# Splitting the last projection of a two-layer graph network into three float32r products

## The chip, the cores and the metric

The kernel runs on one core of one Trainium2 chip. The metric is the device time of one execution in microseconds, the median over several executions. The engines are PE (the tensor engine, which runs matmuls and transposes; PEld is its weight load), DVE (the vector engine), ACT (the scalar engine), POOL (GpSimd) and SP, which here only starts transfers.

## The reference

Two graph layers follow each other on 50000 nodes of 256 features, each with a residual and a layer norm. The first (graph attention, 8 heads) gives x1. The change touches the second alone:

```
x1  = layernorm(x + gat_layer(x, edges, ...))
h   = x1 @ Wc                                   # Wc is 256 x 256
out = segment_sum(h[row] * norm, col) + bc      # 25000 edges and a loop at each node
y   = layernorm(x1 + out)
```

The kernel moves the aggregation in front of the product: it aggregates rows of x1 first, and multiplies the aggregated rows by Wc in its last stage.

## The kernel before

Five stages run one after the other, and each ends with all engines together: edge scores (0 to 561 us of the profile), preparation of weights and segment coefficients (to 668 us), the attention rows of the edges (to 1849 us), the first layer over all nodes (to 2645 us), the edge rows of the second layer (to 2918 us) and, last, the second layer over all nodes (2918 to 3507 us). Below, "the second stage" is the preparation, "the third stage" is the first layer over all nodes, "the fourth stage" the edge rows of the second layer, and "the last stage" the second layer over all nodes.

The last stage goes over 392 tiles of 128 nodes, in 98 blocks of four (`TB = 4`). Buffers for blocks have four slots (`SL = 4`), and a loop body spans `U = 16` tiles. For a tile:

1. SP loads the block's x1 rows into `x1in`; ACT fills the block's slots of `gin_e` with defaults (line 1488), and POOL then gathers four times by index, once for a tile (line 1458).
2. DVE forms `mix` = x1 times a factor plus the gathered row (line 1535).
3. PE transposes the two 128-column halves of `mix` into bank 0 or 1 (line 1471).
4. ACT copies the transposed tile from the bank to `rt_e` (line 1502).
5. PE multiplies it by `wc`, two float32 matmuls into bank 2 to 5 (line 1479), and adds the bias with one bfloat16 matmul of three rows of ones and three rows of parts of bc (line 1481).
6. DVE adds x1 from the bank to give `y_e` (line 1543), takes statistics (lines 1547 and 1553), and for each block a reciprocal (1559), the shift (1565) and the next indices (1526). ACT takes the square root (1509) and writes the normalised rows (1516), and SP stores them.

The order on every engine is written out by `pipeline(engine, units, unroll, depth, steps)`. At turn T each step (lag, fn) handles tile T - lag, in the order of the list, so an engine's queue is fixed and every instruction waits in place for its semaphore. The three lists of the last stage stand in the diff.

With `IDX_AHEAD_E = 12`, DVE adds the residual of a tile four turns behind its mix. `mix` has four slots, so the mix of tile g waits for the transposes of tile g - 4.

The third stage is built like the last one but already splits its operands. There PE transposes two tiles into one bank, ACT copies the pair (512 columns) to a float32r buffer, DVE subtracts that from the bank to get the low part (lines 1209 and 1225, one instruction of 128x512 for each pair), and PE runs three float32r matmuls in place of one float32 matmul (lines 1104 to 1106 and 1126 to 1128). It does this twice for each tile, for two projections. `of_pair` gives the slots of such a pair, `RT = 8` is the number of tiles in the buffer, and `PU = 8` counts the pairs of a loop body.

In the second stage POOL works down a linked chain (lines 527 to 555) of which lines 544 to 548 split bc into three bfloat16 rows, and SP copies the three rows to `bc_parts` (line 501).

Of the kernel before, what the change touches and what calls it, by code (L numbers as in the profile page):

```python
# [6 lines left out]
FP32 = mybir.dt.float32  # L7
# [7 lines left out]
P = 128  # L15
# [64 lines left out]
def build(nc, x, edge_index_cols, edge_dst_cols, edge_next_cols, dst_runs, edge_attr_t,  # L80
# [13 lines left out]
    with ctx:  # L94
        def sb(name, shape, dt=FP32, stack=ctx):
            return stack.enter_context(nc.sbuf_tensor(name, shape, dt))
# [3 lines left out]
        def sem(name):  # L100
            used.append(nc.alloc_semaphore(name))
            return used[-1]
# [19 lines left out]
        out_bias = sb("out_bias", [P, D])  # L122
        bc_parts = sb("bc_parts", [3, D], BF16)
        ones3 = sb("ones3", [3, P], BF16)
        v_diff = sb("v_diff", [P, A, 2 * H])
# [50 lines left out]
        with ExitStack() as ph:  # L176
# [34 lines left out]
            with nc.Block() as block:  # L211
                @block.gpsimd
                def _(pool):
                    nc.gpsimd.memset(ident[:, :], 0.0).then_inc(s_const, 1)
                    nc.gpsimd.memset(one[:, :], 1.0).then_inc(s_const, 1)
                    nc.gpsimd.memset(eps_col[:, :], EPS).then_inc(s_const, 1)
                    nc.gpsimd.memset(ones3[:, :], 1.0).then_inc(s_const, 1)
                    hold(pool, s_const, 4, pool_gate)
                    nc.gpsimd.affine_select(out=ident[:, :], in_=ident[:, :], compare_op=ALU.not_equal, fill=1.0,
                                            base=0, pattern=[[-1, P]], channel_multiplier=1).then_inc(s_const, 1)  # L220
                    hold(pool, s_idx, 16, pool_gate)

                    def gather(b, s, q):

                        hold(pool, a_diff, b + 1 - SL, pool_gate)
                        hold(pool, a_xps, b + 1 - SL, pool_gate)
                        hold(pool, a_idx, b + 1, pool_gate)
                        for t in range(TB):
                            for rows, c in ((xs, t), (xd, TB + t)):
                                nc.gpsimd.indirect_dma_start(  # L230
                                    out=rows[:, s, t, :], out_offset=None, in_=x[:, :],
                                    in_offset=bass.IndirectOffsetOnAxis(ap=idx[:, s, c:c + 1], axis=0),
                                    bounds_check=N - 1, oob_is_err=False).then_inc(a_rows[s], 16)
                    pipeline(pool, EB, SL, SL, [(0, gather)])
                    nc.gpsimd.iota(edge_ids[:, :], pattern=[[P, ET]], base=0, channel_multiplier=1)
# [197 lines left out]
        with s_ph as ph:  # L433
# [32 lines left out]
            bc_one = sb("bc_one", [1, D], stack=ph)  # L466
            bc_rest = sb("bc_rest", [1, D], stack=ph)
            bc_16 = sb("bc_16", [1, 3, D], BF16, stack=ph)
            GRP = [(j, min(4, CT - j)) for j in range(0, CT, 4)]
# [10 lines left out]
            with nc.Block() as block:  # L480
                @block.sync
                def _(sp):
# [16 lines left out]
                    hold(sp, s_bc, 1, sp_gate)  # L499
                    for i in range(3):  # L500
                        sp.dma_start(bc_parts[i:i + 1, :], bc_16[:, i, :]).then_inc(s_bc_put, 16)
                    hold(sp, s_bc_put, 48, sp_gate)
                    hold(sp, s_same_out, 16, sp_gate)
# [3 lines left out]
                def _(pool):  # L507
# [35 lines left out]

                    link(nc.gpsimd.tensor_copy(bc_16[:, 0, :], bc_one[:, :]))
                    link(nc.gpsimd.tensor_tensor(bc_rest[:, :], bc_one[:, :], bc_16[:, 0, :], ALU.subtract))
                    link(nc.gpsimd.tensor_copy(bc_16[:, 1, :], bc_rest[:, :]))
                    link(nc.gpsimd.tensor_tensor(bc_rest[:, :], bc_rest[:, :], bc_16[:, 1, :], ALU.subtract))
                    nc.gpsimd.tensor_copy(bc_16[:, 2, :], bc_rest[:, :]).then_inc(s_bc, 1)

# [855 lines left out]
        e_rt = sem("e_rt")  # L1405
        e_rt_sb = sem("e_rt_sb")
        e_o = sem("e_o")
# [8 lines left out]
        with ExitStack() as ph:  # L1416
# [4 lines left out]
            mix = sb("mix", [P, 4, D], stack=ph)  # L1421
            rt = sb("rt_e", [P, 4, A, P], stack=ph)
            y = sb("y_e", [P, SL, TB, D], stack=ph)
# [6 lines left out]
            with nc.Block() as block:  # L1430
# [34 lines left out]
                @block.tensor  # L1465
                def _(pe):
                    def transpose(g, r, q):
                        pe.wait_ge(e_mix, g + 1)
                        wait_reuse(pe, e_rt_sb, g - 1)
                        for a in range(A):  # L1470
                            last = nc.tensor.transpose(bank[r % 2][:, a * P:(a + 1) * P], mix[:, r % 4, a * P:(a + 1) * P],  # L1471
                                                       ident[:, :])
                        last.then_inc(e_rt, 1)

                    def project(g, r, q):
                        pe.wait_ge(e_rt_sb, g + 1)
                        wait_reuse(pe, e_y, g - 3)
                        for a in range(A):
                            nc.tensor.matmul(bank[2 + r % 4][:, 0:D], rt[:, r % 4, a, :], wc[:, a, :], start=a == 0, stop=False)  # L1479

                        last = nc.tensor.matmul(bank[2 + r % 4][:, 0:D], ones3[:, :], bc_parts[:, :], start=False, stop=True)  # L1481
                        last.then_inc(e_o, 1)
                    pipeline(pe, NT, U, 2, [(0, transpose), (2, project)])

                @block.scalar
                def _(act):
# [12 lines left out]
                    def evacuate(g, r, q):  # L1499
                        act.wait_ge(e_rt, g + 1)  # L1500
                        wait_reuse(act, e_o, g - 3)
                        nc.scalar.activation(rt[:, r % 4, :, :], bank[r % 2][:, 0:D].rearrange("p (a e) -> p a e", a=A), ACT.Copy
                                             ).then_inc(e_rt_sb, 1)

# [6 lines left out]
                    def finish(g, r, q):  # L1511
                        s, t = r // TB, r % TB
                        if t == 0:
# [3 lines left out]
                                             scale=rstd[:, s, t:t + 1]).then_inc(e_fin, 1)  # L1517
                    pipeline(act, NT, U, U, [(0, evacuate), (7, std), (1, refill_used), (13, finish)])

                @block.vector  # L1520
                def _(dve):
# [7 lines left out]
                    def mix_rows(g, r, q):  # L1529
                        s, t = r // TB, r % TB  # L1530
                        if t == 0:
# [3 lines left out]
                        nc.vector.scalar_tensor_tensor(mix[:, r % 4, :], xin[:, s, t, :], gin[:, s, t, D:D + 1],  # L1535
                                                       gin[:, s, t, 0:D], ALU.mult, ALU.add).then_inc(e_mix, 1)

                    def add_residual(g, r, q):
# [22 lines left out]
                    def shifts(g, r, q):  # L1561
                        if r % TB == TB - 1:
# [3 lines left out]
                                                           ALU.mult, ALU.mult).then_inc(e_shift, 1)  # L1566
                    pipeline(dve, NT, U, U, [(IDX_AHEAD_E, mix_rows), (IDX_AHEAD_E + 4, add_residual), (IDX_AHEAD_E + 5, stats),
                                             (IDX_AHEAD_E + 6, aggregate), (IDX_AHEAD_E + 8, scale), (IDX_AHEAD_E + 9, shifts),
                                             (0, indices)])
# [42 lines left out]
```

## Time and profile before

| what | value |
|---|---|
| median of three runs | 3501.94 us (3500.21 to 3508.02) |
| the profiled execution's own time | 3508.72 us |
| its span, from the first to the last instruction | 3506.9 us |
| busy in the span: PE, PEld | 3075.1 us (88%), 2391.3 us (68%) |
| busy in the span: DVE, ACT, POOL | 2575.8, 1726.4, 2209.8 us |
| mean granted clock of TensorE | 0.93 of full |

An engine's busy time is the union of its instructions' spans. Matmuls are pipelined, so that a busy PE can still have room; an instruction's length is longer than its distance to the next one where two overlap. "Idle before" is the time an engine stood still ahead of an instruction, with what released it behind the arrow. PEclk is the clock granted to TensorE, as a share of its full 2.4 GHz; the lower level, 0.5, is 1.2 GHz.

### The profile page before, as it was taken

To read this page: it belongs to the slowest core of one execution; us is meant where nothing else is said; L and a number is where in the kernel's file an instruction comes from. 1 tells how busy PE (TensorE), PEld (TensorE's weight loads), DVE (VectorE), ACT (ScalarE), POOL (GpSimd) and SP (SyncE) were. 2 spreads that over 40 slices of the span, in tenths; PEclk is the share of its full clock that TensorE was granted. 3 is DMA by queue.
4 is the path that set the end of the run, shared out by engine and by line. 5 is a ranking of instruction groups with operands and counts; after the bars stand their busy time and mean duration, and the time that the engine had idled before them with its cause. 6 is when DMAs were issued, how large, how long until landed. Compare 5 with 4: busy or idle time off the path is not lost. (4 is left out here: it accounts for less than half of the span.)

```text
span 3506.9 us, 68639 instructions
## 1 busy us (share of the span) xinstructions
PE 3075.1 (88%) x16716; PEld 2391.3 (68%) x16716; DVE 2575.8 (73%) x6371; ACT 1726.4 (49%) x3945; POOL 2209.8 (63%) x2174
## 2 busy tenths in 40 slices
PE   4888783499999999999987999999994557999998
PEld 1333331388888888888877999999994554666665
DVE  4332335768777777777777999999994556888887
ACT  1222222122222222222226999999994555777777
POOL 7777775634334433433437888888876776777774
PEclk8988886699999999999998999999996768999999
DMA  5444442011111111111114555555546886776776
GB/s 158 157 156 154 151 157 77 27 35 43 54 53 52 44 54 53 46 51 53 54 41 123 166 162 159 163 167 162 159 137 187 230 231 175 221 217 215 221 218 194
DMA packets 266414, 453.89 MB, mean 129 GB/s; under 512 B 57704, under 2 KB 182602, under 8 KB 265974
## 3 DMA queue, kind: packets, MB, share of 16 engines
q1 hardware_dynamic: 193934, 334.36, 29.2%
q0 software_dynamic: 72128, 118.90, 13.5%
q8 instruction: 20, 0.33, 0.0%
q14 instruction: 36, 0.29, 0.0%
q10 hardware_dynamic: 296, 0.00, 0.0%
HBM read 332.66 MB, written 183.59 MB: 147 GB/s over the span
## 5 line engine op out<-in xcount | busy, mean ns | idle before, releaser
L834 DVE SCALAR_TENSOR_TENSOR acc<-bank,beta_cols_sb,acc 128x256 f32<-128x256 f32 x1176 | 506.1, 477 | 265.9 <-PE bank L897 262.5
L895 PE MATMUL bank<-w_hi,hi 128*128 128x512 f32 x1568 | 614.9, 392 | 15.6 <-POOL lo L766 15.6
L896 PE MATMUL bank<-w_lo,hi 128*128 128x512 f32 x1568 | 610.9, 390 | 0.0
L897 PE MATMUL bank<-w_hi,lo 128*128 128x512 f32 x1568 | 610.8, 390 | 0.0
L1458 POOL DMA_INDIRECT gin_e<-gcn_tab,lidx_e x392 | 402.4, 1027 | 157.1 <-issue 136.1
L766 POOL TENSOR_TENSOR lo<-dt,hi 128x1024 fp32r<-128x1024 f32 x49 | 117.2, 2393 | 593.6 <-ACT hi L800 580.5
L807 ACT ACTIVATE acc<-bank,beta_cols_sb 128x256 f32<-128x256 f32 x392 | 164.8, 474 | 655.6 <-PE bank L897 641.6
L1063 POOL DMA_INDIRECT gin<-gat_tab,lidx x392 | 396.6, 1012 | 108.3 <-issue 101.4
L1479 PE MATMUL bank<-wc,rt_e 128*128 128x256 f32 x1568 | 404.3, 380 | 0.0
L895 PEld LDWEIGHTS bank<-w_hi,hi 128*128 128x128 f32 x1568 | 294.8, 188 | 75.4 <-issue 15.8
L897 PEld LDWEIGHTS bank<-w_hi,lo 128*128 128x128 f32 x1568 | 294.8, 188 | 61.4
L896 PEld LDWEIGHTS bank<-w_lo,hi 128*128 128x128 f32 x1568 | 295.0, 188 | 59.6
L316 DVE TENSOR_TENSOR df<-xs,xd 128x1024 f32<-128x1024 f32 x49 | 60.0, 1224 | 324.6 <-DMA xd<-in_x,idx 324.6
L1479 PEld LDWEIGHTS bank<-wc,rt_e 128*128 128x128 f32 x1568 | 267.9, 191 | 20.5
L1104 PE MATMUL bank<-m_hi,xt_hi 128*128 128x258 f32 x784 | 259.0, 330 | 3.0 <-DVE res L1219 3.0
L1126 PE MATMUL bank<-cwo_hi,rt_hi 128*128 128x256 f32 x784 | 253.5, 323 | 1.0 <-DVE y L1241 1.0
L776 POOL DMA_INDIRECT last_of<-note x196 | 194.1, 990 | 88.3 <-issue 46.7
L1186 ACT ACTIVATE xo<-y,shift,rstd 128x256 f32<-128x256 f32 x392 | 231.2, 593 | 31.4 <-DVE shift L1265 31.3
L230 POOL DMA_INDIRECT xd<-in_x,idx x196 | 207.4, 1058 | 59.7 <-issue 59.4
L230 POOL DMA_INDIRECT xs<-in_x,idx x196 | 201.5, 1028 | 68.5 <-issue 58.2
L1302 POOL DMA_INDIRECT xr<-x_tab,idx_d x196 | 195.8, 999 | 72.5 <-issue 56.1
L1071 POOL TENSOR_TENSOR xb<-xin,out_bias 128x1024 f32<-128x1024 f32 x98 | 235.8, 2406 | 2.1
(228 smaller groups left out, 8022.8 us busy)
## 6 DMA issues: line engine op xcount, KB each, us to landing
x_tab<-xo SPq DMA_DIRECT2D x98, 520.0 KB, 4.6
xin<-in_x SPq DMA_DIRECT2D x98, 512.0 KB
x1in<-x_tab SPq DMA_DIRECT2D x98, 512.0 KB
out_x<-xo_e SPq DMA_DIRECT2D x98, 512.0 KB, 2.8
gat_tab<-grow SPq DMA_DIRECT2D x49, 520.0 KB, 3.7
gcn_tab<-trow SPq DMA_DIRECT2D x49, 520.0 KB
diff_t<-d_t SPq DMA_DIRECT2D x49, 512.0 KB, 3.2
dt<-diff_t SPq DMA_DIRECT2D x49, 512.0 KB, 4.1
```

The costliest lines, as they stand in the source:

```text
L230: nc.gpsimd.indirect_dma_start(out=rows[:, s, t, :], out_offset=None, in_=x[:, :], in_offset=bass.IndirectOffsetOnAxis(ap=idx[:, s, c:c + ...
L834: nc.vector.scalar_tensor_tensor(acc[:, t % 2, h, :], bank[n][:, h * D:(h + 1) * D], beta_cols_sb[:, 2 * n + h, bass.ds(u, 1)], acc[:, t % ...
L895: nc.tensor.matmul(bank[n][:, :], hi[:, s, a, e], w_hi[:, a, w], start=a == 0, stop=False)
L896: nc.tensor.matmul(bank[n][:, :], hi[:, s, a, e], w_lo[:, a, w], start=False, stop=False)
L897: last = nc.tensor.matmul(bank[n][:, :], lo[:, s, a, e], w_hi[:, a, w], start=False, stop=a == A - 1)
L1063: nc.gpsimd.indirect_dma_start(out=gin[:, s, t, :], out_offset=None, in_=gat_tab[:, :], in_offset=bass.IndirectOffsetOnAxis(ap=lidx[:, s, ...
L1071: nc.gpsimd.tensor_tensor(xb[:, s, :, :], xin[:, s, :, :], out_bias[:, :].unsqueeze(1).to_broadcast([P, TB, D]), ALU.add).then_inc(c_xb, 1)
L1104: nc.tensor.matmul(to, xt_hi[:, r % XT, a, :], m1_hi[:, a, :], start=a == 0, stop=False)
L1126: nc.tensor.matmul(to, rt_hi[:, r % RT, a, :], cwo_hi[:, a, :], start=a == 0, stop=False)
L1186: nc.scalar.activation(xo[:, s, t, 0:D], y[:, s, t, :], ACT.Identity, bias=shift[:, s, t:t + 1], scale=rstd2[:, s, t:t + 1]).then_inc(c_fi ...
L1458: nc.gpsimd.indirect_dma_start(out=gin[:, s, t, :], out_offset=None, in_=gcn_tab[:, :], in_offset=bass.IndirectOffsetOnAxis(ap=lidx[:, s, ...
L1479: nc.tensor.matmul(bank[2 + r % 4][:, 0:D], rt[:, r % 4, a, :], wc[:, a, :], start=a == 0, stop=False)
```

## The change

The last stage splits its operands as the third stage does.

- `wc` is split into `wc_hi` and `wc_lo` by two DVE instructions at the start of the last stage, ahead of the first indices.
- PE transposes two tiles into one bank of 512 columns. ACT evacuates the pair in one instruction to `rt_hi_e` (float32r), and DVE makes `rt_lo_e` with one subtraction over the pair (the new `mix_low`).
- Each of the two float32 matmuls of a tile becomes three float32r matmuls. The bias matmul has two float32r rows in place of three bfloat16 rows.
- PE's `project` lies four turns behind the transposes, not two. On DVE the addition and all that follows lie two turns later, and so do ACT's square root and its last step.
- In the second stage POOL's five instructions on bc become three, and SP's three copies become two.

```diff
-bc_parts = sb("bc_parts", [3, D], BF16)
-ones3 = sb("ones3", [3, P], BF16)
+bc_parts = sb("bc_parts", [2, D], FP32R)
+ones2_f = sb("ones2_f", [2, P])
+ones2 = sb("ones2", [2, P], FP32R)
...
-    bc_rest = sb("bc_rest", [1, D], stack=ph)
-    bc_16 = sb("bc_16", [1, 3, D], BF16, stack=ph)
+    bc_pair = sb("bc_pair", [1, 2, D], FP32R, stack=ph)
...
-            for i in range(3):
-                sp.dma_start(bc_parts[i:i + 1, :], bc_16[:, i, :]).then_inc(s_bc_put, 16)
-            hold(sp, s_bc_put, 48, sp_gate)
+            for i in range(2):
+                sp.dma_start(bc_parts[i:i + 1, :].bitcast(FP32), bc_pair[:, i, :].bitcast(FP32)).then_inc(s_bc_put, 16)
+            hold(sp, s_bc_put, 32, sp_gate)
...
-            link(nc.gpsimd.tensor_copy(bc_16[:, 0, :], bc_one[:, :]))
-            link(nc.gpsimd.tensor_tensor(bc_rest[:, :], bc_one[:, :], bc_16[:, 0, :], ALU.subtract))
-            link(nc.gpsimd.tensor_copy(bc_16[:, 1, :], bc_rest[:, :]))
-            link(nc.gpsimd.tensor_tensor(bc_rest[:, :], bc_rest[:, :], bc_16[:, 1, :], ALU.subtract))
-            nc.gpsimd.tensor_copy(bc_16[:, 2, :], bc_rest[:, :]).then_inc(s_bc, 1)
+            link(nc.gpsimd.tensor_copy(ones2[:, :], ones2_f[:, :]))
+            link(nc.gpsimd.tensor_copy(bc_pair[:, 0, :], bc_one[:, :]))
+            nc.gpsimd.tensor_tensor(bc_pair[:, 1, :], bc_one[:, :], bc_pair[:, 0, :].bitcast(FP32), ALU.subtract
+                                    ).then_inc(s_bc, 1)
...
-    rt = sb("rt_e", [P, 4, A, P], stack=ph)
+    rt_hi = sb("rt_hi_e", [P, RT, A, P], FP32R, stack=ph)
+    rt_lo = sb("rt_lo_e", [P, RT, A, P], FP32R, stack=ph)
+    wc_hi = sb("wc_hi", [P, A, D], FP32R, stack=ph)
+    wc_lo = sb("wc_lo", [P, A, D], FP32R, stack=ph)
...
             def transpose(g, r, q):
                 pe.wait_ge(e_mix, g + 1)
-                wait_reuse(pe, e_rt_sb, g - 1)
+                if r % 2 == 0:
+                    wait_reuse(pe, e_rt_lo, PU * q + r // 2 - 1)
                 for a in range(A):
-                    last = nc.tensor.transpose(bank[r % 2][:, a * P:(a + 1) * P], mix[:, r % 4, a * P:(a + 1) * P],
+                    at = r % 2 * D + a * P
+                    last = nc.tensor.transpose(bank[r // 2 % 2][:, at:at + P], mix[:, r % 4, a * P:(a + 1) * P],
                                                ident[:, :])
                 last.then_inc(e_rt, 1)
 
             def project(g, r, q):
-                pe.wait_ge(e_rt_sb, g + 1)
+                if r % 2 == 0:
+                    pe.wait_ge(e_rt_hi, PU * q + r // 2 + 1)
+                    pe.wait_ge(e_rt_lo, PU * q + r // 2 + 1)
+                if isinstance(g, int):
+                    pe.wait_ge(e_wsplit, 2)
                 wait_reuse(pe, e_y, g - 3)
                 for a in range(A):
-                    nc.tensor.matmul(bank[2 + r % 4][:, 0:D], rt[:, r % 4, a, :], wc[:, a, :], start=a == 0, stop=False)
-
-                last = nc.tensor.matmul(bank[2 + r % 4][:, 0:D], ones3[:, :], bc_parts[:, :], start=False, stop=True)
+                    to = bank[2 + r % 4][:, 0:D]
+                    nc.tensor.matmul(to, rt_hi[:, r % RT, a, :], wc_hi[:, a, :], start=a == 0, stop=False)
+                    nc.tensor.matmul(to, rt_hi[:, r % RT, a, :], wc_lo[:, a, :], start=False, stop=False)
+                    nc.tensor.matmul(to, rt_lo[:, r % RT, a, :], wc_hi[:, a, :], start=False, stop=False)
+
+                last = nc.tensor.matmul(bank[2 + r % 4][:, 0:D], ones2[:, :], bc_parts[:, :], start=False, stop=True)
                 last.then_inc(e_o, 1)
-            pipeline(pe, NT, U, 2, [(0, transpose), (2, project)])
+            pipeline(pe, NT, U, 2, [(0, transpose), (4, project)])
...
             def evacuate(g, r, q):
-                act.wait_ge(e_rt, g + 1)
-                wait_reuse(act, e_o, g - 3)
-                nc.scalar.activation(rt[:, r % 4, :, :], bank[r % 2][:, 0:D].rearrange("p (a e) -> p a e", a=A), ACT.Copy
-                                     ).then_inc(e_rt_sb, 1)
+                if r % 2 == 1:
+                    act.wait_ge(e_rt, g + 1)
+                    wait_reuse(act, e_o, g + 1 - RT)
+                    nc.scalar.activation(of_pair(rt_hi, r, RT), bank[r // 2 % 2][:, :], ACT.Copy).then_inc(e_rt_hi, 1)
...
-            pipeline(act, NT, U, U, [(0, evacuate), (7, std), (1, refill_used), (13, finish)])
+            pipeline(act, NT, U, U, [(0, evacuate), (9, std), (1, refill_used), (15, finish)])
...
+            def mix_low(g, r, q):
+                if r % 2 == 1:
+                    dve.wait_ge(e_rt_hi, PU * q + r // 2 + 1)
+                    nc.vector.tensor_tensor(of_pair(rt_lo, r, RT), bank[r // 2 % 2][:, :],
+                                            of_pair(rt_hi, r, RT).bitcast(FP32), ALU.subtract).then_inc(e_rt_lo, 1)
...
-            pipeline(dve, NT, U, U, [(IDX_AHEAD_E, mix_rows), (IDX_AHEAD_E + 4, add_residual), (IDX_AHEAD_E + 5, stats),
-                                     (IDX_AHEAD_E + 6, aggregate), (IDX_AHEAD_E + 8, scale), (IDX_AHEAD_E + 9, shifts),
+            nc.vector.tensor_copy(wc_hi[:, :, :], wc[:, :, :]).then_inc(e_wsplit, 1)
+            dve.wait_ge(e_wsplit, 1)
+            nc.vector.tensor_tensor(wc_lo[:, :, :], wc[:, :, :], wc_hi[:, :, :].bitcast(FP32), ALU.subtract
+                                    ).then_inc(e_wsplit, 1)
+            pipeline(dve, NT, U, U, [(IDX_AHEAD_E, mix_rows), (IDX_AHEAD_E + 2, mix_low),
+                                     (IDX_AHEAD_E + 6, add_residual), (IDX_AHEAD_E + 7, stats),
+                                     (IDX_AHEAD_E + 8, aggregate), (IDX_AHEAD_E + 10, scale), (IDX_AHEAD_E + 11, shifts),
                                      (0, indices)])
```

## Rows read from the trace of the kernel before

**Rows 1.** The chain that ended last, 2900 to 3507 us: its shares by line.

```profile
by line: PE bank L1479 55.7%; PE bank L1471 23.6%; PE bank L1481 13.5%; issue 1.2%; POOL gin_e L1458 0.5%; DMA gin_e<-gcn_tab,lidx_e 0.5%; ACT xo_e L1516 0.5%; ACT gin_e L1488 0.2%; POOL fill_e L1450 0.2%; DVE st_e L1547 0.1%; DVE mix L1535
```

**Rows 2.** Busy time by stretch: third stage, fourth stage, last stage. Columns stand in the first line.

```profile
core 0: us, PE busy (x) PEld busy (x) DVE busy (x) ACT busy (x) POOL busy (x), PEclk, DMA share, GB/s
2000.00:2600.00 600.00, 600.00 (x4930) 580.38 (x4929) 600.00 (x1849) 574.77 (x1463) 516.14 (x540) 1.00 0.51 163
2700.00:2850.00 150.00, 88.44 (x464) 79.00 (x464) 83.86 (x147) 78.38 (x176) 114.95 (x116) 0.69 0.89 230
2940.00:3480.00 540.00, 540.00 (x2619) 352.08 (x2618) 478.78 (x1775) 419.95 (x930) 388.33 (x378) 1.00 0.71 217
```

**Rows 3.** Timeline of PE in the last stage: start, length, operation.

```profile
3301.29 0.44 PE L1471 MATMUL bank<-ident,mix 128*128 128x128 f32 x2
3301.56 1.03 PE L1479 MATMUL bank<-wc,rt_e 128*128 128x256 f32 x4
...
3302.73 0.44 PE L1471 MATMUL bank<-ident,mix 128*128 128x128 f32 x2
```

**Rows 4.** Timeline of VectorE in the last stage.

```profile
3304.29 0.13 DVE L1565 SCALAR_TENSOR_TENSOR shift_e<-mv_e,rstd_e 128x4 f32<-128x4 f32 x1
...
3304.41 0.47 DVE L1535 SCALAR_TENSOR_TENSOR mix<-x1in,gin_e 128x256 f32<-128x256 f32 x1
...
3306.68 0.45 DVE L1535 SCALAR_TENSOR_TENSOR mix<-x1in,gin_e 128x256 f32<-128x256 f32 x1
...
3331.25 0.18 DVE L1559 RECIPROCAL rstd_e<-rstd_e 128x4 f32<-128x4 f32 x1
3331.42 0.48 DVE L1535 SCALAR_TENSOR_TENSOR mix<-x1in,gin_e 128x256 f32<-128x256 f32 x1
```

**Rows 5.** Waits, 2940 to 3480 us: total us, times, longest.

```profile
ACT rt_e L1502 <- PE bank L1471: 119.4, 277, 1.1
DVE y_e L1543 <- PE bank L1481: 32.4, 144, 0.2
```

**Rows 6.** First and last addition of the last stage, with their count.

```profile
L1543 DVE TENSOR_TENSOR y_e<-x1in,bank x392: 404/421/422, 2934.3 to 3497.5; 128x256 f32<-128x256 f32 x196
```

**Rows 7.** Timeline of PE in the third stage.

```profile
2001.04 0.38 PE L1093 MATMUL bank<-ident,xin 128*128 128x128 f32 x2
...
2001.38 0.28 PE L1105 MATMUL bank<-m_lo,xt_hi 128*128 128x258 f32 x1
...
2002.92 0.38 PE L1093 MATMUL bank<-ident,xin 128*128 128x128 f32 x2
```

**Rows 8.** Timeline of VectorE in the third stage, and line 1241 counted over 600 us.

```profile
2006.24 0.68 DVE L1225 TENSOR_TENSOR rt_lo<-bank,rt_hi 128x512 fp32r<-128x512 f32 x1
2006.85 0.47 DVE L1241 SCALAR_TENSOR_TENSOR y<-bank,rstd,xb 128x256 f32<-128x256 f32 x1
...
2007.65 0.65 DVE L1209 TENSOR_TENSOR xt_lo<-bank,xt_hi 128x512 fp32r<-128x512 f32 x1
2008.23 0.40 DVE L1219 TENSOR_TENSOR res<-gin,bank 128x257 f32<-128x257 f32 x1
...
2000.00:2600.00 600.00, 144.63 (x308) 1.00 0.51 163
```

**Rows 9.** Groups of instructions, 2940 to 3480 us: busy us, mean ns, idle before.

```profile
L1458 POOL DMA_INDIRECT gin_e<-gcn_tab,lidx_e x378 | 388.4, 1027 | 151.2 <-issue 132.1 <-ACT gin_e L1488 19.1
...
L1502 ACT ACTIVATE rt_e<-bank 128x256 f32<-128x256 f32 x374 | 142.5, 381 | 120.5 <-PE bank L1471 119.4 <-issue 0.9
```

**Rows 10.** Timeline of PE in the fourth stage, eight transposes at each clock level.

```profile
2742.38 1.06 PE L1367 MATMUL bank<-ident,scaled 128*128 128x128 f32 x8 [1.58 <-DVE pfx_d L1327]
...
2753.64 1.94 PE L1367 MATMUL bank<-ident,scaled 128*128 128x128 f32 x8 [3.71 <-DVE pfx_d L1327]
```

**Rows 11.** Timeline of POOL in the second stage.

```profile
649.83 0.39 POOL L548 CAST bc<-bc_rest 1x256 bf16<-1x256 f32 x1
651.92 3.38 POOL L552 TENSOR_TENSOR cwo<-wg,means 128x256 f32<-128x256 f32 x2 [1.70 <-ACT means L577]
```

More of the change, by code:

```diff
@@ L216, in _ @@
                     nc.gpsimd.memset(eps_col[:, :], EPS).then_inc(s_const, 1)
-                    nc.gpsimd.memset(ones3[:, :], 1.0).then_inc(s_const, 1)
+                    nc.gpsimd.memset(ones2_f[:, :], 1.0).then_inc(s_const, 1)
                     hold(pool, s_const, 4, pool_gate)
@@ L1405, in build @@
         e_rt = sem("e_rt")
-        e_rt_sb = sem("e_rt_sb")
+        e_rt_hi = sem("e_rt_hi")
+        e_rt_lo = sem("e_rt_lo")
+        e_wsplit = sem("e_wsplit")
         e_o = sem("e_o")
```

## The prediction

> **What bounds the kernel now.** I read the chain that ended last for the last stage first. PE's three lines hold 93% of it [rows 1], and by stretch PE is busy 540 of 540 us there, with DVE at 479, ACT at 420 and POOL at 388 [rows 2]. The reader is to see that no other engine is full, so the stage runs at PE's pace. PE's timeline gives that pace: the transposes of one tile start at 3301.29 and those of the next at 3302.73, 1.44 us, of which the two transposes take 0.27 us to the next start and the float32 passes and the bias the rest [rows 3]. The two waits that matter agree: ACT and DVE both wait for PE [rows 5]. From the first to the last addition of the stage there are 391 intervals in 3497.5 - 2934.3 = 563.2 us, 1.440 us each [rows 6]. That is the number that the change must move.
>
> Then I looked at the next engine, DVE, since the change gives it work. Its busy share (479 of 540) overstates its load, since an instruction's last 0.07 us or so overlaps the next one when that is not waiting (0.65 us long, 0.58 us to the next start) [rows 8]; I take distances between starts where it ran without a wait. Two whole tiles (mix, addition, two statistics) lie between the mixes at 3304.41 and 3306.68, 2.27 us [rows 4]. So four tiles take 4.54 us; shift and indices add 3304.41 - 3304.29 = 0.12 us and the reciprocal 3331.42 - 3331.25 = 0.17 us for each block. A block costs DVE 4.83 us, 1.21 us for a tile. DVE thus has 1.44 - 1.21 = 0.23 us for each tile to spare, or 0.46 us for a pair.
>
> **The change, part by part.**
>
> PE. The third stage shows the new mix of operations: a turn of four transposes and twelve float32r matmuls from 2001.04 to 2002.92, 1.88 us; two transposes and the first matmul behind them take 2001.38 - 2001.04 = 0.34 us [rows 7]. With m for a matmul, 2 x 0.34 + 10m = 1.88, so m = 0.12 us and a pair of transposes 0.22 us. A tile of the new last stage has two transposes and six matmuls, 0.94 us. No row has a float32r matmul of two rows. It costs at least nothing, and at most a float32 pass of as many columns, 1.03 / 4 = 0.26 us [rows 3]; I take 0.12 us, since it is nearest to the other float32r matmuls. PE: 1.06 us a tile (0.94 to 1.20), 0.38 us less than now. PE is no longer the bound.
>
> DVE. The new subtraction reads 128x512 from a bank, as lines 1225 and 1209 do. From its start to the next one's it takes 2006.85 - 2006.24 = 0.61 us ahead of an instruction with a pointer operand, and 2008.23 - 2007.65 = 0.58 us ahead of a plain tensor_tensor [rows 8]. Here the addition, a plain one, follows it: 0.58 us, upper end 0.61. Two for each block: 4.83 + 1.16 = 5.99 us to 6.05 us. I take 6.02 us, 1.505 us a tile. That is more than the 0.46 us of slack for a pair can hold, by 0.12 us or more, so DVE becomes the bound and the stage gets longer: 391 x 1.505 = 588.5 us against 563.2 us, +25.3 us.
>
> Beside that row, the Trainium skill ("VectorE: DVE Perf Modes", section on the TRN2 errata) gives a Vector instruction that reads PSUM 120 cycles and one for each column at 0.96 GHz, which for 512 columns is 0.66 us. By that estimate a block would take 4.83 + 1.32 = 6.15 us and the stage 601 us, 13 us more than my sum; the trace has such lengths too (0.65 and 0.68 us) but shorter distances between starts, so I keep to the distances.
>
> Can a queue that is full at DVE run without bubbles? The third stage has this very structure, twice: DVE is busy 600 of 600 us and does 308 tiles in it [rows 2, 8], 1.95 us each, with two of these subtractions for a pair. So pairs, the evacuation by ACT ahead of the subtraction, and PE behind both need not open gaps. In the last stage's order, the subtraction of a pair stands two turns behind its second mix, that is behind about 3 us of other DVE work; what must happen in between is two transposes (0.22 us) and ACT's copy. ACT's copy of 256 columns is 0.381 us now [rows 9], so one of 512 is at most 0.76 us, and ACT, at 420 of 540 us now [rows 2], gets no more to do in all. PE's project needs the low part of a pair that DVE made one turn earlier, and the addition needs a project that PE did two turns earlier, 1.06 us of work against 3 us. So I cost the longer lags at nothing; they are hidden by DVE's own work.
>
> POOL and transfers. POOL does one gather for each tile, (388.4 + 132.1) / 378 = 1.38 us with its issue time [rows 9]. It is under 1.505, so it hides behind DVE. The transfers of a block's x1 rows are now released two additions later relative to the mix that needs them; about 7 turns of 1.5 us remain. No cost. The same loads move the same bytes, and their share of the queues (0.71 [rows 2]) can only fall.
>
> Start and end of the stage. The split of `wc` is two DVE instructions of 128x512 ahead of the first indices, at most 2 x 0.68 us [rows 8]; DVE then waits several microseconds for the first gathers, which wait for ACT's fills anyway: nothing, or 1.4 us if not hidden. The first addition comes behind two more mixes (0.47 us less the overlap, 0.40 us each [rows 4]) and one subtraction, +1.4 us. At the end six turns have no mix left, so they take 0.4 us less each than 1.505, -2.4 us. Together -1 us.
>
> The second stage. POOL loses two or so of its instructions on bc (0.39 us for one of them), but behind them it waits 1.70 us for ACT's means [rows 11], which come from PE. What is saved goes into that wait, as does SP's missing copy. Nothing; at most -1 us if the wait were to shrink with it.
>
> The sum: +25.3 - 1 = +24 us. It is made against the profiled span of 3506.9 us, which gives 3531 us, or 3533 us with the 1.8 us that lie around the span. The median of the runs, 3501.94 us, is 6.8 us below the profiled execution's own time; the difference carries over, so I predict 3526 us, +0.7%.
>
> **The rivals.**
>
> (a) Faster: the subtraction fits into DVE's slack. It would decide if it cost under 0.46 us for a pair. Then POOL's 1.38 us is the next floor: 391 x (1.38 - 1.44) = -24 us, 3478 us. For it speaks that DVE now waits 32.4 us for PE [rows 5] and is 61 us short of full. Against it, the rows at 0.58 and 0.61 us leave no room for 0.46. Between 0.44 and 0.50 us the change would show as nothing. Chance 5% faster, 5% within 0.2%.
>
> (b) Bubbles: the chain mix, transposes, copy, subtraction, project, addition has two more handovers, and if ACT is late DVE waits in place with the additions and the next mix queued behind it, for which PE and POOL then wait. ACT's long instruction order (a fill, a square root, a finishing step ahead of a copy) speaks for it; the third stage speaks against it. If half of a 0.38 us copy were exposed in each tile, +0.19 x 391 = +74 us, 3600 us. A quarter of that, 3545 us, is more likely. Chance 10% for over 10 us of it.
>
> (c) The clock. PE would stand idle 0.44 of every 1.5 us. Granted clock was 1.00 in the last and third stages, where PE is full, and 0.69 in the fourth, where PE is busy 88 of 150 us [rows 2]; eight transposes take 1.06 us at the full level and 1.94 us at the lower one [rows 10], behind idle times of 1.58 and 3.71 us. At the lower level PE needs 1.06 x 1.83 = 1.94 us a tile, is the bound again, and each such tile costs 0.43 us more: with half of the tiles, +85 us, 3611 us. Any share above nothing counts. Against it speaks that the new idle times are under 1 us each. Chance 5%.
> The Trainium skill ("TensorE: Matmul & The Clock Gate", section on the second failure mode, PSUM-queue depth-cycling) says that frequent short idles between groups of matmuls can make the clock swing between its levels, which is this rival.
>
> (d) The change doesn't do what it says, with PE staying at 1.44 us: PE at over 1.44 would need float32r matmuls of 0.17 us, which the third stage excludes at the full clock. Within (c).
>
> **How the numbers follow.** The forecast, DVE as the bound at 1.49 to 1.53 us a tile, has 75%; its own range is 3518 to 3537 us. The 80% range takes in 1.47 us (+11 us) below and a quarter of the bubbles and some start-up loss above, 1.60 us (+60 us): 3512 to 3562 us. Some 0.2% (7 us) is what a measurement of this kernel can tell from no change. Faster 5%, within it 5%, slower 90%.
>
> **What would show it.** In the changed kernel's profile: PE's line of the chain gives way to DVE's; DVE is busy nearly all of the last stage with no waits for PE, PE about 70%; 391 additions are 1.49 to 1.53 us apart; `rt_lo_e` instructions start 0.58 us ahead of the addition; granted clock still 1.00; the second stage ends at the same time. Waits of DVE for `rt_hi_e` would mean (b), a clock under 1.00 (c), and an addition less than 1.44 us behind the last one (a).

## The result: 0.33% slower, half of the forecast loss

The changed kernel takes 3510.5 us in the median (3507.14 to 3520.97, 8 runs), the kernel before 3499.74 us (3496.13 to 3508.02, 8 runs). The ratio is 1.0033, with a 95% interval from 1.0018 to 1.0048, that is +11.6 us (+6 to +17). I had forecast +24 us and a range that began at 3512 us; the time lies 1.5 us below it. The kernel before is 2.2 us faster in the median of these eight runs than in the three that the forecast stood on, which is more than that 1.5 us; the loss is half of the forecast one all the same. The direction and the engine were right, the size was not.

**The profile after.** The first view is the chain of the last stage, by line, which answers to [rows 1]:

```profile
by line: DVE st_e L1566 20.0%; DVE y_e L1562 19.3%; DVE rt_lo_e L1554 18.0%; issue 17.5%; DVE mix L1548 9.5%; DVE mv_e L1572 4.5%; DVEq L68 1.5%; DVEq L1553 1.1%; PE bank L1490 0.6%; PE bank L1494 0.6%; PE bank L1477 0.5%; DVEq L74 0.5%; DV
```

PE's three lines led there with 93%; now DVE's lines lead and PE's hold under 2%. The last stretch of [rows 2], in the changed kernel:

```profile
core 0: us, PE busy (x) PEld busy (x) DVE busy (x) ACT busy (x) POOL busy (x), PEclk, DMA share, GB/s
...
2940.00:3480.00 540.00, 527.32 (x3306) 416.07 (x3306) 540.00 (x1925) 394.27 (x735) 373.95 (x368) 1.00 0.66 215
```

In the last stage DVE is busy 540 of 540 us (479 before), and the granted clock is still 1.00. PE is at 527 us of 540, though, where I had expected about 70%. That is the first sign of a second wrong term. The waits of the stage (total us, times, longest) hold none of DVE's:

```profile
ACT rt_hi_e L1516 <- PE bank L1477: 142.6, 159, 1.4
...
POOL gin_e L1462 <- ACT gin_e L1501: 60.0, 63, 1.1
...
PE bank L1477 <- DVE mix L1548: 0.8, 5, 0.2
```

ACT waits for PE's transposes, POOL for ACT's fills, PE a little for the mix. Nobody holds DVE up, so its period is the sum of its own instructions. The count of additions, as in [rows 6]:

```profile
L1562 DVE TENSOR_TENSOR y_e<-x1in,bank x392: 376/403/421, 2922.1 to 3495.6; 128x256 f32<-128x256 f32 x196
```

3495.6 - 2922.1 = 573.5 us for 391 intervals, 1.467 us each, against 563.2 us before: +10.3 us. DVE's timeline over one block shows the period inside the stage (start, length):

```profile
3304.91 0.13 DVE L1578 RECIPROCAL rstd_e<-rstd_e 128x4 f32<-128x4 f32 x1
3304.97 0.44 DVE L1548 SCALAR_TENSOR_TENSOR mix<-x1in,gin_e 128x256 f32<-128x256 f32 x1
...
3306.09 0.18 DVE L1584 SCALAR_TENSOR_TENSOR shift_e<-mv_e,rstd_e 128x4 f32<-128x4 f32 x1
3306.20 0.47 DVE L1548 SCALAR_TENSOR_TENSOR mix<-x1in,gin_e 128x256 f32<-128x256 f32 x1
3306.59 0.68 DVE L1554 TENSOR_TENSOR rt_lo_e<-bank,rt_hi_e 128x512 fp32r<-128x512 f32 x1
3307.20 0.40 DVE L1562 TENSOR_TENSOR y_e<-x1in,bank 128x256 f32<-128x256 f32 x1
...
3309.06 0.13 DVE L1539 COPY lidx_e<-last_sb 128x4 int32 x1
3309.10 0.47 DVE L1548 SCALAR_TENSOR_TENSOR mix<-x1in,gin_e 128x256 f32<-128x256 f32 x1
...
3310.91 0.45 DVE L1548 SCALAR_TENSOR_TENSOR mix<-x1in,gin_e 128x256 f32<-128x256 f32 x1
```

The subtraction at 3306.59 stands 0.61 us ahead of the next start, the other one of the block 0.60 us. From the mix at 3304.97 to the one at 3310.91 a block takes 5.94 us, and over the four blocks from there to 3328.57 it takes 5.90 us on average, 1.475 us a tile. I had 6.02 us. The stage as a whole begins with DVE's first instruction, in the kernel before and in the changed one:

```profile
2918.62 0.97 DVE L1526 COPY lidx_e<-last_sb 128x4 int32<-128x4 int32 x3 [6.02 <-PEq L1295]
```

```profile
2903.89 1.21 DVE L1586 CAST wc_hi<-wc 128x512 fp32r<-128x512 f32 x1 [5.37 <-PEq L1294]
```

The stage takes 3506.9 - 2918.6 = 588.3 us before and 3505.0 - 2903.9 = 601.1 us after: +12.8 us. Of these, 2.5 us lie ahead of the first addition (15.7 us became 18.2 us; forecast +1.4), 10.3 us between the first and the last, and none behind the last (9.4 us in both). The profiled execution of the kernel before took 3508.72 us, about as much as the slowest of its runs, and spent 14.7 us more ahead of the last stage, in code that is all but the same; that is why its whole span is 1.9 us longer than the changed kernel's, and why the stage times and the medians are compared here and not the spans.

PE's timeline, the counterpart of [rows 3] and of [rows 7]:

```profile
3305.54 0.43 PE L1477 MATMUL bank<-ident,mix 128*128 128x128 f32 x2
3305.73 0.37 PE L1490 MATMUL bank<-wc_hi,rt_hi_e 128*128 128x256 f32 x1
...
3306.41 0.28 PE L1492 MATMUL bank<-wc_hi,rt_lo_e 128*128 128x256 f32 x1
3306.62 0.38 PE L1494 MATMUL bank<-bc_parts,ones 2*128 2x256 f32 x1
3306.93 0.44 PE L1477 MATMUL bank<-ident,mix 128*128 128x128 f32 x2
```

A turn in which PE does not wait takes 6.93 - 5.54 = 1.39 us, not 1.06. The bias matmul starts 0.21 us behind the last product, where the products stand 0.12 us apart, and the transposes start 0.31 us behind the bias.

In the second stage POOL's wait for ACT's means grew from 1.70 us [rows 11] to 2.95 us, as much as the chain ahead of it got shorter:

```profile
645.70 3.39 POOL L551 TENSOR_TENSOR cwo<-wg,means 128x256 f32<-128x256 f32 x2 [2.95 <-ACT means L576]
```

### The profile page after: what moved, and what is told of

It reads as the page before. It is cut to its first block and busy times, and to the rows that moved or that the text cites. A ratio compares the mean times of both kernels' runs of the same rounds, so it can differ in the third digit from the quotient of the medians.

```text
span 3505.0 us, 69883 instructions
## 1 busy us (share of the span) xinstructions
PE 3057.4 (87%) x17500; PEld 2464.7 (70%) x17500; DVE 2587.1 (74%) x6569; ACT 1689.9 (48%) x3749; POOL 2201.3 (63%) x2172
## 5 line engine op out<-in xcount | busy, mean ns | idle before, releaser
L1490 PE MATMUL bank<-wc_hi,rt_hi_e 128*128 128x256 f32 x784 | 254.6, 325 | 0.0
L1105 PE MATMUL bank<-m_hi,xt_lo 128*128 128x258 f32 x784 | 223.1, 285 | 0.0
```

The source lines that it names most:

```text
L1490: nc.tensor.matmul(to, rt_hi[:, r % RT, a, :], wc_hi[:, a, :], start=a == 0, stop=False)
```

## The experiments

Two things were to be told apart: whether DVE alone is the bound (and which of its terms was too large), and what the bias matmul costs PE.

**Doubling the suspected cost.** `low_twice` is the changed kernel with the subtraction done twice, once into a scratch tile.

```diff
+wait_reuse(dve, e_zero, PU * q + r // 2)
+nc.vector.tensor_tensor(zero_e[:, :], bank[r // 2 % 2][:, :],
+                        of_pair(rt_hi, r, RT).bitcast(FP32), ALU.subtract).then_inc(e_zero, 1)
 nc.vector.tensor_tensor(of_pair(rt_lo, r, RT), bank[r // 2 % 2][:, :],
                         of_pair(rt_hi, r, RT).bitcast(FP32), ALU.subtract).then_inc(e_rt_lo, 1)
```

> The changed kernel with a second, equal subtraction for each pair, written to a scratch tile. Theory, DVE is the bound: another 0.60 us a pair, 1.475 to 1.775 us a tile, 391 x 0.30 = +117 us against the changed kernel, about 3628 us. Rival, DVE has room left or hides part of it: less than +90 us. Rival, the clock falls when PE is idle more (1.39 us of work in 1.78 us): more than +117 us and a granted clock under 1.00 in the last stage.

Measured: 3627.6 us in one run. The stretch from 2940 to 3480 us and the additions:

```profile
2940.00:3480.00 540.00, 441.07 (x2753) 346.42 (x2752) 540.00 (x1756) 334.97 (x609) 326.97 (x310) 1.00 0.61 177
```

```profile
L1567 DVE TENSOR_TENSOR y_e<-x1in,bank x392: 374/400/422, 2929.2 to 3616.2; 128x256 f32<-128x256 f32 x196
```

The stage's additions span 687.0 us, 113.5 us more than in the changed kernel, for 196 extra instructions: 0.58 us each, where the timeline has 0.60 us from its start to the next. DVE is the bound, and a subtraction costs the distance between starts that I had taken for it. The clock did not fall with PE at 441 of 540 us.

**Taking the cost away.** `low64` narrows the subtraction to 64 of the 512 columns; the rest of `rt_lo_e` is filled with zeros once, at the start of the last stage, so that most of the low product is left out.

```diff
-nc.vector.tensor_tensor(of_pair(rt_lo, r, RT), bank[r // 2 % 2][:, :],
-                        of_pair(rt_hi, r, RT).bitcast(FP32), ALU.subtract).then_inc(e_rt_lo, 1)
+nc.vector.tensor_tensor(of_pair(rt_lo, r, RT)[:, 0:64], bank[r // 2 % 2][:, 0:64],
+                        of_pair(rt_hi, r, RT)[:, 0:64].bitcast(FP32), ALU.subtract).then_inc(e_rt_lo, 1)
...
+nc.vector.memset(zero_e[:, :], 0.0).then_inc(e_zero, 1)
+dve.wait_ge(e_zero, 1)
+for k in range(RT // 2):
+    nc.vector.tensor_copy(of_pair(rt_lo, 2 * k, RT), zero_e[:, :]).then_inc(e_zero, 1)
+dve.wait_ge(e_zero, 1 + RT // 2)
```

> The changed kernel with its low-part subtraction on DVE narrowed from 512 to 64 columns of the pair (rt_lo_e is filled with zeros once, so most of the low product is left out). Theory: DVE is the bound of the changed kernel at 1.475 us a tile, and PE is close behind at 1.39 us (its turn in the changed kernel's timeline between two starts where it did not wait). The subtraction loses about 448 columns, 0.47 us a pair, DVE falls to 1.24 us, PE becomes the bound at 1.39 us: 391 x (1.39 - 1.44) = -20 us against the kernel before, about 3480 us, and DVE waits for PE. Rival, the PE term as I predicted it (1.06 us): PE is not the bound, POOL's gathers are at 1.30 to 1.38 us, -23 to -55 us, and DVE waits for gathers. Second rival, DVE is not the bound: no change from the changed kernel, +11 us.

Measured: 3487.46 us against 3500.9 us, ratio 0.9957 (0.994 to 0.9973), -15 us. DVE now waits for PE, and the additions stand 544.4 / 391 = 1.392 us apart, PE's turn:

```profile
DVE y_e L1564 <- PE bank L1496: 23.0, 127, 0.2
```

```profile
L1564 DVE TENSOR_TENSOR y_e<-x1in,bank x392: 408/422/422, 2931.8 to 3476.2; 128x256 f32<-128x256 f32 x196
```

From the first to the last addition that is 563.2 - 544.4 = 18.8 us less than in the kernel before; filling `rt_lo_e` takes some 2 us of it back at the start of the stage. So the change, had DVE not become the bound, would have gained 15 to 19 us and not the 23 to 55 us of the rival, which takes PE's turn at 1.06 us.

**The bias matmul.** `low64_nobias` leaves it out of that kernel (bc is not added), and `before_nobias` leaves it out of the kernel before; the last product then closes the sum. The line that goes, in the first of the two:

```diff
-last = nc.tensor.matmul(bank[2 + r % 4][:, 0:D], ones2[:, :], bc_parts[:, :], start=False, stop=True)
```

> As the kernel with the narrowed subtraction, and in addition the float32r bias matmul of two rows is left out (bc is not added). Theory: that matmul costs PE about 0.4 us more than the 0.12 us of my prediction (0.21 us ahead of it and 0.31 us behind it), so without it PE needs about 0.95 us a tile and POOL is the bound at 1.30 to 1.38 us: -23 to -55 us against the kernel before, and 3 to 35 us faster than the kernel with the narrowed subtraction alone. Rival, the bias matmul costs 0.12 us: the two kernels take the same time.

> The kernel before without its bfloat16 bias matmul (bc is not added). Theory: PE is the bound before, and its bias matmul takes 0.21 us of the 1.44 us, so PE falls to 1.23 us and POOL becomes the bound at 1.30 to 1.38 us: -23 to -55 us. Rival, PE's float32 passes hide the bias: no change.

Measured: 3452.21 us, ratio 0.9865 (0.9849 to 0.9881), -47 us, and 3466.49 us, ratio 0.9903 (0.9887 to 0.992), -34 us. The additions and DVE's wait for gathers, first for `low64_nobias`, then for `before_nobias`:

```profile
L1563 DVE TENSOR_TENSOR y_e<-x1in,bank x392: 385/412/423, 2924.8 to 3435.8; 128x256 f32<-128x256 f32 x196
...
DVE mix L1549 <- DMA gin_e<-gcn_tab,lidx_e: 21.8, 34, 1.7
```

```profile
L1542 DVE TENSOR_TENSOR y_e<-x1in,bank x392: 396/414/423, 2931.6 to 3451.7; 128x256 f32<-128x256 f32 x196
...
DVE mix L1534 <- DMA gin_e<-gcn_tab,lidx_e: 50.7, 64, 1.8
```

The additions stand 511.0 / 391 = 1.307 us and 520.1 / 391 = 1.330 us apart, and the mix waits for gathers in both: POOL's pace of 1.30 us is the next floor. It lies below the 1.38 us that I had worked out for it, since part of what I counted as POOL's issue time was slack: in both timelines a gather mostly takes 1.00 us and the next one starts 0.30 us behind its end, where in the kernel before that gap is often longer, up to 2.1 us.

**The same matmul with all rows.** `before_bias128` keeps the result: `bc_parts` and `ones3` get 128 rows, of which the new ones of `bc_parts` are zero.

```diff
-bc_parts = sb("bc_parts", [3, D], BF16)
-ones3 = sb("ones3", [3, P], BF16)
+bc_parts = sb("bc_parts", [P, D], BF16)
+ones3 = sb("ones3", [P, P], BF16)
...
+link(nc.gpsimd.memset(bc_parts[:, :], 0.0))
```

> The kernel before with the bias matmul over all 128 rows (rows 3 to 127 of bc_parts are zero, all rows of ones3 are one), the same result. Theory A: the bias costs so much because PE changes between operands of 128 rows and of 3 rows; with 128 rows it costs about 0.11 us in place of 0.21, -20 to -40 us. Theory B: it is the price of a matmul of another type between float32 ones: no change, within 7 us.

Measured: 3461.83 us against 3500.9 us, ratio 0.9885 (0.9868 to 0.9901), -40 us. PE's turn and the additions:

```profile
3299.74 0.27 PE L1482 MATMUL bank<-bc_parts,ones 128*128 128x256 bf16 x1
3299.85 0.38 PE L1472 MATMUL bank<-ident,mix 128*128 128x128 f32 x2
3300.07 1.03 PE L1480 MATMUL bank<-wc,rt_e 128*128 128x256 f32 x4
3300.93 0.27 PE L1482 MATMUL bank<-bc_parts,ones 128*128 128x256 bf16 x1
3301.04 0.38 PE L1472 MATMUL bank<-ident,mix 128*128 128x128 f32 x2
...
L1544 DVE TENSOR_TENSOR y_e<-x1in,bank x392: 391/414/423, 2934.6 to 3453.7; 128x256 f32<-128x256 f32 x196
```

In the kernel before, the bias stands between the products and the transposes of [rows 3] like this:

```profile
3302.52 0.28 PE L1481 MATMUL bank<-bc_parts,ones 3*128 3x256 bf16 x1
```

There the bias starts 0.96 us behind the first product, the transposes 0.21 us behind the bias and the products 0.27 us behind the transposes; with 128 rows these are 0.86, 0.11 and 0.22 us, and the turn is 1.19 us in place of 1.44 us. The additions are 519.1 / 391 = 1.328 us apart, and DVE's mix waits for gathers (50.6 us from 2940 to 3480 us), so this is POOL's floor again. This is theory A, and it is a version that beats both kernels with the float32 products kept.

`before_bias64` and `before_bias32` give the matmul 64 and 32 rows.

> The kernel before with its bias matmul over 64 rows (3 with the parts of bc, the rest zero), the same result. With 3 rows the next transposes start 0.21 us behind the bias, with 128 rows 0.11 us. Theory A, any change of the row count between neighbouring matmuls costs PE the 0.1 us on either side: the bias of 64 rows still costs 0.21 us and the stage stays at 1.44 us a tile. Theory B, the cost shrinks with the rows: between 0.11 and 0.21 us.

> The same with 32 rows. Theory A: 0.21 us and no change against the kernel before, as with 64 rows. Theory B: nearer to 0.21 us than with 64 rows.

Measured: 3504.51 us and 3500.93 us, one run each, against 3494.87 us: no gain. With 64 rows the turn is still 3302.55 - 3301.11 = 1.44 us and the bias still takes 0.21 us to the next start; the timeline with 32 rows is the same:

```profile
3301.11 0.44 PE L1472 MATMUL bank<-ident,mix 128*128 128x128 f32 x2
...
3302.34 0.28 PE L1482 MATMUL bank<-bc_parts,ones 64*128 64x256 bf16 x1
3302.55 0.44 PE L1472 MATMUL bank<-ident,mix 128*128 128x128 f32 x2
```

So the cost does not shrink in proportion to the rows: of the four counts tried, 3, 32 and 64 rows pay the same, and 128 rows, as its neighbours have, pay 0.25 us a turn less.

**The same for the float32r bias.** `after_bias128` gives the changed kernel's bias 128 rows, and `low64_bias128` does so in the kernel with the narrowed subtraction.

```diff
-bc_parts = sb("bc_parts", [2, D], FP32R)
-ones2_f = sb("ones2_f", [2, P])
-ones2 = sb("ones2", [2, P], FP32R)
+bc_parts = sb("bc_parts", [P, D], FP32R)
+ones2_f = sb("ones2_f", [P, P])
+ones2 = sb("ones2", [P, P], FP32R)
...
+link(nc.gpsimd.tensor_scalar(head_b[:, :], bias_bc[:, 0:D], 0.0, None, ALU.mult))
+link(nc.gpsimd.tensor_copy(bc_parts[:, :], head_b[:, :]))
```

> The changed kernel with its float32r bias matmul over 128 rows (rows 2 to 127 of bc_parts zero, all rows of ones2 one), the same result. Theory: DVE alone is the bound, at 1.475 us a tile, so nothing changes against the changed kernel: +8 to +14 us against the kernel before, though PE's turn falls from 1.39 to about 1.07 us. Rival: PE's 1.39 us, so close to 1.475, still held DVE up now and then; then this kernel is some 5 to 15 us faster than the changed one.

> The narrowed subtraction (64 of 512 columns, most of the low product left out) together with the bias over 128 rows. Theory: the number of rows is what makes the bias dear (two rows cost PE 0.21 us ahead and 0.31 us behind, against 0.12 us), so PE falls to 1.07 us and POOL's gathers bind at 1.30 us, as in the kernel without a bias matmul: -45 to -52 us against the kernel before. Rival: the float32r matmul costs this whatever its rows; then it stays at -13 us, as with the narrowed subtraction alone.

Measured: 3514.75 us, ratio 1.004 (1.0026 to 1.0053), +14 us, as the changed kernel within the intervals; and 3452.11 us, ratio 0.9853 (0.9833 to 0.9873), -51 us. The stretch from 2940 to 3480 us and part of PE's timeline of `after_bias128`:

```profile
2940.00:3480.00 540.00, 441.71 (x3306) 393.15 (x3306) 540.00 (x1929) 393.45 (x733) 419.70 (x371) 1.00 0.70 213
...
3304.21 0.28 PE L1494 MATMUL bank<-wc_hi,rt_lo_e 128*128 128x256 f32 x1
3304.33 0.28 PE L1496 MATMUL bank<-bc_parts,ones 128*128 128x256 f32 x1
3304.45 0.38 PE L1479 MATMUL bank<-ident,mix 128*128 128x128 f32 x2
```

Products, bias and transposes follow each other at 0.12 us, PE falls from 527 to 442 us, DVE stays at 540, and the time doesn't move: PE's 1.39 us did not hold DVE up at all. In `low64_bias128`, where DVE is not the bound, the same edit frees 36 us (-15 became -51 us against the kernel before), and the additions are 509.4 / 391 = 1.303 us apart:

```profile
L1566 DVE TENSOR_TENSOR y_e<-x1in,bank x392: 389/411/426, 2932.6 to 3442.0; 128x256 f32<-128x256 f32 x196
```

**The reciprocal.** `stall_recip` puts DVE's reciprocal two turns earlier, right behind the statistics that ACT's square root needs.

```diff
-(IDX_AHEAD_E + 8, aggregate), (IDX_AHEAD_E + 10, scale), (IDX_AHEAD_E + 11, shifts),
+(IDX_AHEAD_E + 8, aggregate), (IDX_AHEAD_E + 8, scale), (IDX_AHEAD_E + 9, shifts),
```

> The changed kernel with DVE's reciprocal in the same turn as the last statistics of its block (two turns earlier), so that it waits for ACT's square root each time, as it did in the kernel before. The mis-sized term: in the kernel before the mix came 0.17 us behind the start of a reciprocal that had waited; in the changed kernel 0.06 us behind one that had not. Theory: the distance belongs to the wait, so here it is 0.17 us again, and the wait itself shows ahead of the reciprocal (0.4 to 0.6 us a block): +50 to +75 us against the changed kernel. Rival: the distance belongs to the place or to the kernel, and stays at 0.06 us.

Measured: 3709.26 us in one run, far more than expected, but the disputed distance is as the theory has it:

```profile
3302.77 0.13 DVE L1584 SCALAR_TENSOR_TENSOR shift_e<-mv_e,rstd_e 128x4 f32<-128x4 f32 x1
3302.82 0.16 DVE L1539 COPY lidx_e<-last_sb 128x4 int32 x1
3302.89 0.48 DVE L1548 SCALAR_TENSOR_TENSOR mix<-x1in,gin_e 128x256 f32<-128x256 f32 x1
...
3309.70 0.18 DVE L1578 RECIPROCAL rstd_e<-rstd_e 128x4 f32<-128x4 f32 x1 [2.15 <-ACT rstd_e L1522]
3309.87 0.48 DVE L1548 SCALAR_TENSOR_TENSOR mix<-x1in,gin_e 128x256 f32<-128x256 f32 x1
...
2940.00:3480.00 540.00, 453.13 (x2407) 362.97 (x2408) 409.61 (x1407) 287.02 (x535) 270.73 (x273) 0.84 0.49 156
```

Behind the reciprocal that has waited, at 3309.70, the mix starts 0.17 us later, as in the kernel before [rows 4], where in the changed kernel it is 0.06 us (3304.91 to 3304.97). So it is for 29 of the 60 reciprocals from 2960 to 3440 us (0.17 or 0.18 us); behind 29 others the mix starts later still, by 0.30 to 0.73 us, and behind two by 0.10 and 0.11 us. The kernel before has the same groups (40, 40 and 3 of 83). What makes the longer ones is open, but 0.06 us never occurs in either, and the changed kernel has nothing but 0.06 and 0.07 us. Shift, indices and mix in one run take 0.05 + 0.07 us again, as in [rows 4]; where each stands alone in its turn, as in the changed kernel, indices take 0.04 us. The size missed because the wait is 99.5 us in 58 blocks (from 2940 to 3400 us), 1.7 us each and not 0.5: the square root stands in ACT's order behind the evacuation of the pair, which waits for PE. With these longer waits, PE's granted clock was 0.84 over the stretch shown, and POOL's gathers waited 168.1 us for indices. What each of the three contributes was not taken apart.

## Why the prediction was wrong

- *PE's share of the chain gives way to DVE's.* Right: 93% to under 2%, DVE full, no waits, and doubling the subtraction moved the time by what it costs.
- *The subtraction at 0.58 to 0.61 us.* Right: 0.60 us in the timeline, 0.58 us in `low_twice`.
- *Four tiles of other DVE work at 4.54 us.* Right: without the small instructions and the two subtractions, the block from 3304.97 leaves 5.94 - 0.21 - 1.21 = 4.52 us.
- *The reciprocal at 0.17 us, shift and indices at 0.12 us for each block.* Wrong, and this is the step that failed. They cost 0.06 us and about 0.09 to 0.15 us. I had read the reciprocal's distance behind a wait (the first line below ends at 3331.12, and the reciprocal of [rows 4] starts at 3331.25), and charged it to a DVE that would never wait; `stall_recip` shows the distance behind a wait again. A block takes 5.90 us and not 6.02 us, which over 98 blocks is 12 us, half of the forecast loss, because the forecast is the small difference of two large numbers: 1.505 - 1.440 = 0.065 us a tile, of which 0.03 was this term. Between the first and the last addition the forecast comes to 25.3 - 2.4 = +22.9 us, the runs show +10.3 us, and this term is 12 us of the difference. The third stage of the kernel before, where DVE does not wait, has the right number, 0.06 us from the first of two reciprocals to the second, and the forecast did not use it:

```profile
3330.96 0.16 DVE L1553 BATCH_NORM_AGGREGATE mv_e<-st_e 128x2 f32<-128x6 f32 x1
```

```profile
2011.08 0.14 DVE L1232 RECIPROCAL rstd<-rstd 128x4 f32<-128x4 f32 x1
2011.14 0.14 DVE L1258 RECIPROCAL rstd<-rstd 128x4 f32<-128x4 f32 x1
```

- *PE at 1.06 us, 0.94 to 1.20.* Wrong, and outside its bounds: 1.39 us. Of the 0.33 us above the forecast, 0.28 us lie on the two sides of the bias, 0.21 + 0.31 us in place of two times 0.12 us, and the rest at the transposes and the first product. The upper bound came from a float32 pass of 128 rows. The bias's own row in the kernel before gave 0.21 us for three rows, more than the 0.12 us taken, but not the whole of this price. It did not decide the time, since DVE was slower still; `after_bias128` shows this.
- *POOL at 1.38 us as the next floor.* Too high by 0.07 us, and without effect.
- *No bubbles, the longer lags at nothing.* Right, DVE waited for nobody between 2940 and 3480 us.
- *Rival (c), the clock.* Did not happen: 1.00 in the changed kernel, and also with PE at 82% in `low_twice` and `after_bias128`, where it stood idle 0.65 and 0.53 us at a time in the mean. The clock did fall in `stall_recip`, to 0.84, where PE waited 72.9 us for the mix in 58 times, 1.3 us in the mean and 1.7 us at most. The Trainium skill ("TensorE: Matmul & The Clock Gate", section on PSUM-queue depth-cycling) says that frequent short idles between groups of matmuls can make the clock swing. `stall_recip` agrees with it; the idle times of 0.5 to 0.7 us in the other two did not have that effect.
- *The Trainium skill's price* ("VectorE: DVE Perf Modes", section on the TRN2 errata), an estimate of 0.66 us, is close to the instruction's length of 0.68 us, but in a full queue the distance of 0.60 us counts. A forecast by that estimate, +37 us, would have missed the measured +12 us by 25 us, of which 12 us are again the small instructions.
- *The second stage and the start.* What POOL saved in the second stage went into its wait, as forecast. The first addition of the last stage came 2.5 us later, not 1.4; the first gather came only 0.2 us later (3.2 us behind the stage's first instruction, 3.0 us before), so the split of `wc` was all but hidden, and what makes up the rest was not taken apart.

## What to carry to other kernels

When an engine is about to become the bound, price its whole round from distances between starts in stretches where it never waits, for the small instructions too; a distance read behind a wait is too long. When the forecast is a small difference between two periods, an error of 2% in one of them is half of the answer, so give the range that width. Before replacing a matmul's operands, look at what stands beside it: the cheapest gain here was a bias matmul given the same 128 rows as its neighbours.

## What the runs showed of the hardware

In this kernel, a bias matmul with fewer rows than its neighbours costs PE extra on both sides. In bfloat16 between float32 products and transposes, 3, 32 and 64 rows gave the same turn of 1.44 us, and 128 rows gave 1.19 us. In float32r, 2 rows cost 0.52 us of the turn and 128 rows 0.24 us or so. The weight loads show where it goes: first the changed kernel, then `after_bias128`.

```profile
3306.29 0.19 PEld L1492 LDWEIGHTS bank<-wc_hi,rt_lo_e 128*128 128x128 f32 x1
3306.61 0.18 PEld L1494 LDWEIGHTS bank<-bc_parts,ones 2*128 2x128 f32 x1
```

```profile
3304.10 0.19 PEld L1494 LDWEIGHTS bank<-wc_hi,rt_lo_e 128*128 128x128 f32 x1
3304.21 0.19 PEld L1496 LDWEIGHTS bank<-bc_parts,ones 128*128 128x128 f32 x1
```

With 2 rows, the load of the bias starts at 3306.61, 0.32 us behind the load ahead of it and together with its matmul (3306.62). With 128 rows, it starts 0.11 us behind the one ahead, and 0.12 us ahead of its own matmul at 3304.33. The bfloat16 bias has the same pattern: with 3 and with 64 rows its load starts within 0.01 us of its matmul, with 128 rows 0.21 us ahead of it. That the missing overlap of load and matmul is the cause fits all of these, but only the row count was varied here.
